# Two edge layers on 12,500 nodes, one core: tiles from slot 11, x in 14 parts from SyncE, 123 head groups, a second set of dense buffers, and the wait for all stores inside the branch

## The chip, the cores and the metric

The kernel runs on one core of a Trainium2 chip. The time is the device time of one launch in microseconds (us). The kernel before takes 1489.74 us, the median of 3 runs (1488.87 to 1492.96). The engines have their own instruction streams and meet at semaphores: TensorE (PE; PEld is its weight load), VectorE (DVE), ScalarE (ACT), GpSimd (POOL) and SyncE (SP). A "q" behind an engine's name means an instruction of its sequencer, such as the issue of a DMA. L1485 is line 1485 of the kernel.

## The reference, cut to what matters

```python
# x [12500,128]; src, dst [200000], sorted by dst; edge_attr [200000,128]; edge_weight [200000]
h    = x @ w0
agg0 = segment_sum(edge_weight[:, None] * h[src], dst, 12500)
x1   = layernorm(x + relu(agg0 + b0))
agg1 = segment_sum(edge_attr, dst, 12500)
y    = relu(concat([x1, agg1], 1) @ W1.T + b1) @ W2.T + b2
out  = layernorm(x1 + y)
```

The destinations are drawn as 12500 u^2 and sorted, so that the first nodes have many edges each and the last ones few.

## The kernel before, in words

The 200,000 edges are cut into 391 groups of 512 (128 partitions x 4). The sum over weighted rows of x is made first, and w0 is applied to the sums. There are two ways to make it.

**The last 271 groups** (all but the HEAD = 120 first) go one to a slot, i = 0 to 270. GpSimd gathers the group's rows of x with four indirect DMAs of 128 rows each (`gather`, L710) into a ring of ROWS_RING = 5 buffers; so the gathers of slot i wait until the matmuls of slot i - 5 are done (`near_ready`). SyncE loads the group's edge attributes into a ring of four, four slots ahead (`load_attr`, L627, four DMAs of 64 KB). `near` on TensorE (L1473 for the attributes, L1485 for the rows) sums over short runs of edges with one-hot matrices that VectorE makes (L779) and ScalarE weighs (L1265). ScalarE copies the result out (L1274), `place` (L1453, L1463) spreads it over a window of nodes, and VectorE adds it to the sums in `area` (L1027).

**The 120 head groups** have few nodes each. Their attribute sums ride along in slots 10 to 129 (L1479), with head attributes that SyncE loads into a ring of two: when `near` of slot i is done, SyncE issues the four attribute loads of slot i + 4 and then the head load of slot i + 2 (`load_head_attr`, L634). Their sums over x take no gather. Each head group is 4 tiles of 128 edges. For a tile, TensorE multiplies two small one-hot matrices, `lanes` and `keys` (L1498), which gives a matrix of nodes by rows of x, ScalarE copies it into `A` (L1290), VectorE adds the overlapping column (L1017), and when the tiles of a chunk (up to 64 nodes) are in, 98 pairs of matmuls, counted as 49 steps, multiply `A` with all of x, held in SBUF as `x_res` (`contract`, L1513). `A` has two halves, so that one fills while the other is multiplied. A planner (`beside`) deals tiles and products to slots: none before FIRST_TILES = 21, none in the last 10 slots, and as even a TensorE load as it can find.

**x_res** lies over the temporary planes of the setup. VectorE does the setup in slots 0 to 17 and a check in slot 19; then, in slot 20, ScalarE issues the loads of x, 6.4 MB in 4 parts and a rest (L1377, L1379), and zeroes 24 columns of `A` in two steps.

**The 33 dense units** (384 nodes each, the last 212) come when their sums are complete: `z` in slot s, then `x1_transposed` in s + 2, `hidden` in s + 3 (L1544 for the sums, L1547 for x1), `y` in s + 4 (L1557), the second residual on VectorE in s + 5, the store in s + 7. All units but the last share one set of buffers, so that they follow each other five slots apart at least. The last unit has its own.

**The end**: every engine reads a flag (are the edges spread so that the wide, slow way must be taken?) and waits for all stores before its branch on the flag. The flag is 0 here, so the branch is not taken.

## Time and profile before

| | |
|---|---|
| median of 3 runs | 1489.74 us |
| the profiled execution, its own time | 1488.46 us |
| its span, first to last instruction | 1486.7 us |
| TensorE's mean granted clock | 0.935 of 2.4 GHz |
| busy: TensorE, VectorE, ScalarE, GpSimd | 1253.3, 1050.8, 777.3, 1047.0 us |
| moved by DMA | 191.95 MB, mean 129 GB/s |

The 1.8 us between the span and the execution's own time lie outside the instructions. The profiled execution is 1.3 us shorter than the median. The busy time of GpSimd counts only the work of a gather, not the pause between two.

### The profile page before, as it was taken

To read this page: it belongs to the slowest core of one execution; us is meant where nothing else is said; L and a number is where in the kernel's file an instruction comes from. 1 tells how busy PE (TensorE), PEld (TensorE's weight loads), DVE (VectorE), ACT (ScalarE), POOL (GpSimd) and SP (SyncE) were. 2 spreads that over 40 slices of the span, in tenths; PEclk is the share of its full clock that TensorE was granted. 3 is DMA by queue.
4 is the path that set the end of the run, shared out by engine and by line. 5 is a ranking of instruction groups with operands and counts; after the bars stand their busy time and mean duration, and the time that the engine had idled before them with its cause. 6 is when DMAs were issued, how large, how long until landed. Compare 5 with 4: busy or idle time off the path is not lost.

```text
span 1486.7 us, 42761 instructions
## 1 busy us (share of the span) xinstructions
PE 1253.3 (84%) x14234; PEld 870.0 (59%) x14234; DVE 1050.8 (71%) x4419; ACT 777.3 (52%) x2317; POOL 1047.0 (70%) x1089
## 2 busy tenths in 40 slices
PE   3562889888898898888988999989998998998974
PEld 2341556656565665666656657656675676666753
DVE  5971778879887587864875886877768677665443
ACT  7520746554646355554554565564556566555331
POOL 7776677777776777777766777777777777676740
PEclk9555899999999999999999999999999999999987
DMA  6459455555555655555433444434444343333420
GB/s 194 114 146 258 139 156 151 159 150 156 151 161 141 166 157 139 159 153 160 126 97 99 112 112 115 112 103 111 113 110 114 105 110 104 100 106 95 114 80 14
DMA packets 210299, 191.95 MB, mean 129 GB/s; under 512 B 25442, under 2 KB 172752, under 8 KB 210080
## 3 DMA queue, kind: packets, MB, share of 16 engines
q1 hardware_dynamic: 170706, 109.64, 26.2%
q0 software_dynamic: 34656, 71.04, 18.0%
q10 hardware_dynamic: 4718, 8.50, 2.0%
q8 instruction: 118, 1.93, 0.6%
q14 instruction: 101, 0.83, 0.2%
HBM read 182.69 MB, written 6.40 MB: 127 GB/s over the span
## 4 chain that ended last, share of the span: by engine, by line
PE 47%; DVE 16%; DMA 12%; issue 6%; ACT 5%; POOL 5%; SPq 5%; ACTq 2%; DVEq 1%
PE chunk_ps L1513 12%; DMA head_attr<-in_attr_dram 11%; PE tile_ps L1498 11%; POOL rows L710 5%; SPq L627 5%; DVE lanes L1003 4%; PE near_ps L1473 3%; PE dense_ps L1544 3%; PE dense_ps L1547 3%; PE near_ps L1485 3%; PE dense_ps L1557 3%; PE group_ps L1463 2%; ACT big L1290 2%; DVE big L1017 2%; PE group_ps L1453 2%
## 5 line engine op out<-in xcount | busy, mean ns | idle before, releaser
L710 POOL DMA_INDIRECT rows<-in_x_dram,src_s x1083 | 1045.9, 966 | 384.7 <-issue 311.8
L1498 PE MATMUL tile_ps<-keys,lanes 128*128 128x392 bf16 (+3 forms) x2100 | 404.9, 319 | 78.9 <-DVE big L1017 47.1
L1290 ACT ACTIVATE big<-tile_ps 128x294 f32 (+4 forms) x700 | 317.1, 467 | 209.3 <-PE tile_ps L1498 173.6
L1003 DVE TENSOR_SCALAR lanes<-ramp,lane_t,parts_t 128x128 bf16<-128x128 f16 x1440 | 377.6, 337 | 2.8 <-PE tile_ps L1498 2.7
L1265 ACT ACTIVATE weighted<-onehot,weight_s 128x32 f32<-128x32 f32 x1084 | 259.0, 310 | 186.9 <-DVE onehot L779 179.0
L1513 PE MATMUL chunk_ps<-big 128*64 128x128 f32 x4312 | 317.3, 283 | 0.3 <-issue 0.3
L1498 PEld LDWEIGHTS tile_ps<-keys,lanes 128*128 128x128 bf16 x2100 | 167.5, 99 | 253.5 <-issue 84.5
L1513 PEld LDWEIGHTS chunk_ps<-big 128*64 128x64 f32 x4312 | 230.4, 137 | 86.6 <-issue 86.6
L1027 DVE TENSOR_TENSOR area<-area,group_ps 128x128 f32 (+11 forms) x271 | 87.6, 323 | 246.5 <-PE group_ps L1463 243.8
L1274 ACT ACTIVATE staged<-near_ps 128x256 f32<-128x256 f32 (+1 forms) x271 | 113.4, 418 | 219.2 <-PE near_ps L1485 218.8
L1017 DVE TENSOR_TENSOR big<-big,tile_ps 128x98 f32 x458 | 150.9, 330 | 96.4 <-ACT big L1290 84.3
L1006 DVE TENSOR_SCALAR keys<-ramp,key_t 128x196 bf16<-128x196 f16 (+7 forms) x480 | 173.9, 362 | 0.0
L1453 PE MATMUL group_ps<-places,staged 128*128 128x68 f32 (+11 forms) x542 | 105.3, 278 | 56.0 <-ACT staged L1274 54.0
L1453 PEld LDWEIGHTS group_ps<-places,staged 128*128 128x128 f32 x542 | 92.6, 201 | 83.6 <-ACT staged L1274 63.5
L1473 PE MATMUL near_ps<-attr_sb,onehot 128*32 128x128 f32 x2168 | 121.4, 298 | 5.6 <-DMA attr_sb<-in_attr_dram 5.6
L1485 PE MATMUL near_ps<-rows,weighted 128*32 128x128 f32 x2168 | 116.3, 289 | 11.4 <-DMA rows<-in_x_dram,src_s 11.4
L1463 PE MATMUL group_ps<-places,staged 128*128 128x68 f32 (+11 forms) x542 | 115.3, 296 | 0.0
L1463 PEld LDWEIGHTS group_ps<-places,staged 128*128 128x128 f32 x542 | 88.4, 205 | 0.0
L1479 PE MATMUL near_ps<-head_attr,attr_onehot 128*32 128x128 f32 x960 | 53.1, 295 | 40.9 <-DMA head_attr<-in_attr_dram 40.6
L779 DVE TENSOR_TENSOR onehot<-iota,local_s 128x128 f32<-128x128 f32 x271 | 76.6, 283 | 9.3 <-ACT area L1319 6.3
L786 DVE TENSOR_SCALAR places<-iota,place_s 128x64 f32<-128x64 f32 (+11 forms) x271 | 77.3, 285 | 0.0
L1485 PEld LDWEIGHTS near_ps<-rows,weighted 128*32 128x32 f32 x2168 | 67.5, 115 | 15.9 <-issue 7.7
(180 smaller groups left out, 1065.7 us busy)
## 6 DMA issues: line engine op xcount, KB each, us to landing
attr_sb<-in_attr_dram SPq DMA_DIRECT2D x1048, 64.0 KB
head_attr<-in_attr_dram SPq DMA_DIRECT2D x120, 256.0 KB
rows<-in_x_dram,src_s POOLq DMA_INDIRECT x1083
out_dram<-x SPq DMA_DIRECT2D x32, 192.0 KB
attr_sb<-in_attr_dram SPq DMA_DIRECT2D x8, 256.0 KB
plane_i<-in_dst_dram ACTq DMA_DIRECT2D x1, 780.0 KB, 6.7
plane_i<-in_src_dram SPq DMA_DIRECT2D x1, 780.0 KB, 6.5
plane_w<-in_weight_dram ACTq DMA_DIRECT2D x1, 780.0 KB, 9.2
```

The source lines that it names most:

```text
L710: pool.indirect_dma_start(rows[:, i % ROWS_RING, c, :], None, x, bass.IndirectOffsetOnAxis(ap=src_s[:, i, c:c + 1], axis=0)).then_inc(gath ...
L1003: V.tensor_scalar(lanes[:, k % TILE_RING, r, :], ramp[:, 0:P], lane_t[:, g, s:s + 1], parts_t[:, r, g, s:s + 1], ALU.is_equal, ALU.mult)
L1006: V.tensor_scalar(keys[:, k % TILE_RING, 0:n], ramp[:, 0:n], key_t[:, g, s:s + 1], None, ALU.is_equal).then_inc(keys_ready, 1)
L1017: V.tensor_tensor(to, to, tile_ps[first_piece[k] % TILE_BANKS][:, 0:BLOCKS], ALU.add).then_inc(tile_added, 1)
L1265: ins = S.activation(weighted[:, i % 2, s, :], onehot[:, i % 2, s, :], ACT.Copy, scale=weight_s[:, i, s:s + 1])
L1290: S.activation(A[:, half_of[c], :, bass.ds(at + (node + skip), n - skip)], product[:, :, skip:n], ACT.Copy).then_inc(tile_copied, 1)
L1453: T.matmul(group_ps[:, P:P + w], staged[:, b, 0, :], places[:, b, 0:w], start=True, stop=True)
L1463: T.matmul(group_ps[:, 0:w], staged[:, b, 1, :], places[:, b, 0:w], start=True, stop=True).then_inc(group_ready, 1)
L1473: T.matmul(near_ps[NEAR * s:NEAR * (s + 1), 0:D], onehot[:, b, s, :], attr_sb[:, i % ATTR_RING, s, :], start=True, stop=True)
L1485: ins = T.matmul(near_ps[NEAR * s:NEAR * (s + 1), D:2 * D], weighted[:, b, s, :], rows[:, i % ROWS_RING, s, :], start=True, stop=True)
L1498: ins = T.matmul(tile_ps[v % TILE_BANKS][:, 0:n * BLOCKS], lanes[:, k % TILE_RING, r, :], keys[:, k % TILE_RING, node * BLOCKS:(node + n) ...
L1513: ins = T.matmul(chunk_ps[CHUNK * k:CHUNK * (k + 1), 0:D], A[:, half_of[c], 2 * pair + k, 0:CHUNK], x_res[:, 2 * pair + k, :], start=(pair ...
```

## The change

- HEAD is 123 in place of 120: 268 slots with four gathers, 492 tiles in 23 chunks (480 in 22). A tile's width is planned with 22.5 nodes in place of 23.8 at full density; the tiles' columns come to 2496 x 98 in both kernels, in 708 pieces in place of 700.
- Tiles start in slot 11. Until slot 20 only one half of `A` fills, from the narrow tiles of the first chunk (15 tiles of 2 x 98 columns in slots 11 to 19); products start in slot 26, as before.
- The setup is in another order: VectorE's tables are ready in slot 9; the turning of the head's sources and the copies of the chunks' bases are ScalarE's; eight dependent passes over one row become one comparison and a matmul. The checks come in slots 11 to 16 and the flag in slot 19, as before.
- x is loaded by SyncE in 14 parts of 7 blocks (458 KB), in slots 9 to 13 over planes that are no longer used, and in slots 20 to 28. The first chunk's product waits part by part.
- SyncE issues a slot's head load before the attribute loads.
- A second set of dense buffers lies in `A` once the last chunk is done, and has a PSUM bank of its own for each half of `hidden`; the products with the sums (L1633) stand right behind `z` there. Units 1 and 31 use it; unit 32's own set has such banks too. `z` of the last units: 257, 260, 262, 266, 269 of 268 slots in place of 260, 265, 270, 275, 276 of 271.
- The wait for all stores stands inside the branch on all engines but SyncE, where it comes behind it.

```diff
-HEAD = 120
+HEAD = 123
+TILE_NODES = 22.5
-FIRST_TILES = 21
+FIRST_TILES = 11
+CHECKED_SLOT = 18
+X_LOAD = 7
+X_EARLY = 5
+X_SLOTS = (9, 20)
...
+    x_part_at = {X_SLOTS[0] + k if k < X_EARLY else X_SLOTS[1] + k - X_EARLY: k for k in range(X_PARTS)}
...
-                elif c is not None and h < PAIRS and left >= PAIR_COST:
+                elif c is not None and h < min(PAIRS, pairs_loaded(i)) and left >= PAIR_COST:
...
-        at += 5 if u != order[-2] else 1
+    for u in order[:-1]:
+        k = min(range(2), key=lambda k: max(open_from[k], complete(u), at + 1))
+        z_slot[u] = at = max(open_from[k], complete(u), at + 1)
+        set_of[u], open_from[k] = k, at + 5
...
+            def load_x(k):
+                if k == 0:
+                    sp.wait_ge(dst_turned, 2)
+                    sp.wait_ge(src_ready, SLOTS)
+                    sp.wait_ge(weight_ready, SLOTS)
+                    sp.wait_ge(head_dst_kept, 1)
+                    sp.wait_ge(head_src_ready, SLOTS)
+                    sp.wait_ge(head_weight_ready, SLOTS)
+                if k == X_EARLY:
+                    sp.wait_ge(temps_done, 1)
+                lo, hi = k * X_LOAD, min((k + 1) * X_LOAD, BLOCKS - 1)
+                sp.dma_start(x_res[:, lo:hi, :], x[lo * P:hi * P, :].rearrange("(h p) d -> p h d", p=P)
+                             ).then_inc(x_loaded, 16)
...
                 if i < NS:
                     sp.wait_ge(near_ready, i + 1)
+                    a = attr_of(i)
+                    if a is not None and a + HEAD_ATTR_RING < HEAD:
+                        load_head_attr(a + HEAD_ATTR_RING)
                     j = i + ATTR_RING
...
                         load_attr(j)
-                    a = attr_of(i)
-                    if a is not None and a + HEAD_ATTR_RING < HEAD:
-                        load_head_attr(a + HEAD_ATTR_RING)
+                    if i in x_part_at:
+                        load_x(x_part_at[i])
...
             wide = of_wide(pool)
-            pool.wait_ge(x2_stored, STORES)
             with pool.If(wide > 0):
+                pool.wait_ge(x2_stored, STORES)
...
-                if not u.own:
-                    wait(pe, s_ready[1], u.before)
+                wait(pe, s_ready[1], u.through)
...
+                if len(u.ps) == 4:
+                    for k in range(HALVES):
+                        hidden_from_sums(u, k)
```

**SyncE, slots 9 to 11.** First before, then now; `big` is `x_res`, and each `near_ready` begins a slot.

```order
L627 DMA attr_sb<-in_attr_dram 128x1x128 [waits near_ready]
L627 DMA attr_sb<-in_attr_dram 128x1x128 x3
L627 DMA attr_sb<-in_attr_dram 128x1x128 [waits near_ready]
L627 DMA attr_sb<-in_attr_dram 128x1x128 x3
L634 DMA head_attr<-in_attr_dram 128x512
L627 DMA attr_sb<-in_attr_dram 128x1x128 [waits near_ready]
L627 DMA attr_sb<-in_attr_dram 128x1x128 x3
L634 DMA head_attr<-in_attr_dram 128x512
```

```order
L673 DMA attr_sb<-in_attr_dram 128x1x128 [waits near_ready]
L673 DMA attr_sb<-in_attr_dram 128x1x128 x3
L701 DMA big<-in_x_dram 128x7x128 [waits head_dst_kept,head_src_ready,weight_ready,head_weight_ready,src_ready,dst_turned]
L680 DMA head_attr<-in_attr_dram 128x512 [waits near_ready]
L673 DMA attr_sb<-in_attr_dram 128x1x128 x4
L701 DMA big<-in_x_dram 128x7x128
L680 DMA head_attr<-in_attr_dram 128x512 [waits near_ready]
```

The head load has moved from behind the four attribute loads to ahead of them, and a part of x follows them.

**ScalarE, slot 20.** First before, then now; L1377 and L1379 are the loads of x, `big<-zero` zeroes columns of `A`.

```order
L1274 ACTIVATE staged<-near_ps 128x384 [waits group_ready,near_ready]
L1377 DMA big<-in_x_dram 128x24x128 [waits temps_done]
L1377 DMA big<-in_x_dram 128x24x128 x2
L1377 DMA big<-in_x_dram 128x25x128
L1379 DMA big<-in_x_dram 84x128
L1383 ACTIVATE big<-zero 128x196x12
L1265 ACTIVATE weighted<-onehot,weight_s 128x32 [waits onehot_ready]
L1265 ACTIVATE weighted<-onehot,weight_s 128x32 x3
L1274 ACTIVATE staged<-near_ps 128x384 [waits group_ready,near_ready]
L1383 ACTIVATE big<-zero 128x196x12
```

```order
L1338 ACTIVATE weighted<-onehot,weight_s 128x32 x3
L1347 ACTIVATE staged<-near_ps 128x384 [waits group_ready,near_ready]
L1433 ACTIVATE big<-zero 128x98x24 [waits temps_done]
L1363 ISA [waits tile_copied,tile_ready]
L1363 ACTIVATE big<-tile_ps 128x98
L636 TENSOR_LOAD tables
L1363 ISA [waits tile_copied,tile_ready]
L1363 ACTIVATE big<-tile_ps 128x98
L1363 ISA [waits tile_copied,tile_ready]
L1363 ACTIVATE big<-tile_ps 128x98
L1338 ACTIVATE weighted<-onehot,weight_s 128x32 [waits onehot_ready]
```

The loads of x are gone from ScalarE, and the copies of tiles (L1363) stand in this slot already.

**TensorE, after the last slot's `near`.** First before, from the last matmuls of unit 30's `y`, then now, from the last matmuls with gathered rows; `dense_ps` before is the shared set, `tile_ps` and `near_ps` now are those of units 31 and 32.

```order
L1555 MATMUL dense_ps<-bias_parts,unit_rows 128x128
L1557 MATMUL dense_ps<-w_sb,hT 128x128 x2
L1525 MATMUL dense_ps<-bias_parts,unit_rows 128x128 [waits s_ready1,sums_added]
L1526 MATMUL dense_ps<-w_sb,area 128x128
L1525 MATMUL dense_ps<-bias_parts,unit_rows 128x128
L1526 MATMUL dense_ps<-w_sb,area 128x128
L1525 MATMUL dense_ps<-bias_parts,unit_rows 128x128
L1526 MATMUL dense_ps<-w_sb,area 128x128
L1525 MATMUL tile_ps<-bias_parts,unit_rows 128x128 [waits sums_added]
L1526 MATMUL tile_ps<-w_sb,area 128x128
L1525 MATMUL tile_ps<-bias_parts,unit_rows 128x128
L1526 MATMUL tile_ps<-w_sb,area 128x128
```

```order
L1585 MATMUL near_ps<-rows,weighted 32x128 x3
L1553 MATMUL group_ps<-places,staged 128x104 [waits sums_added,place_ready,near_copied]
L1563 MATMUL group_ps<-places,staged 128x104
L1640 MATMUL tile_ps<-ident,big 128x128 [waits hT_ready,x1_ready]
L1640 MATMUL tile_ps<-ident,big 128x128 x2
L1624 MATMUL near_ps<-bias_parts,unit_rows 128x128 [waits s_ready1,sums_added]
L1625 MATMUL near_ps<-w_sb,area 128x128
L1624 MATMUL near_ps<-bias_parts,unit_rows 128x128
L1625 MATMUL near_ps<-w_sb,area 128x128
L1633 MATMUL dense_ps<-area,w_sb 128x256 x2
L1652 MATMUL tile_ps<-big,w_sb 128x384 [waits x1T_copied]
L1652 MATMUL chunk_ps<-big,w_sb 128x384 [waits x1T_copied]
```

Before, unit 31's `z` (with the wait for `s_ready1`) stood behind the whole of unit 30's `y`. Now its transposes already stand ahead of unit 32's `z`, which comes right behind the last `place` (L1553, L1563).

## Rows read from the trace of the kernel before

**Rows 1.** The page's costliest group; then a row of the waits, whole span.

```profile
L710 POOL DMA_INDIRECT rows<-in_x_dram,src_s x1083 | 1045.9, 966 | 384.7 <-issue 311.8
...
POOL rows L710 <- PE near_ps L1485: 71.9, 61, 12.8
```

**Rows 2.** GpSimd's waits for TensorE in 100:160, 160:700, 700:1200, 1200:1435 (us, times, longest).

```profile
POOL rows L710 <- PE near_ps L1485: 12.8, 1, 12.8
...
POOL rows L710 <- PE near_ps L1485: 21.3, 19, 2.3
...
POOL rows L710 <- PE near_ps L1485: 15.7, 19, 2.8
...
POOL rows L710 <- PE near_ps L1485: 22.1, 22, 2.8
```

**Rows 3.** Windows: length, busy PE, PEld, DVE, ACT, POOL, clock, DMA share, GB/s.

```profile
20.00:120.00 100.00, 58.35 (x512) 38.56 (x512) 74.07 (x252) 47.56 (x138) 76.74 (x77) 0.57 0.46 129
120.00:155.00 35.00, 6.22 (x52) 3.51 (x52) 4.48 (x20) 6.24 (x9) 17.37 (x18) 0.50 0.88 246
155.00:700.00 545.00, 481.93 (x5873) 331.61 (x5865) 416.80 (x1827) 295.56 (x885) 402.20 (x416) 0.98 0.56 154
700.00:1200.00 500.00, 466.20 (x5151) 317.26 (x5151) 379.91 (x1604) 282.81 (x855) 372.15 (x388) 0.99 0.40 111
```

**Rows 4.** Timeline around the loads of x: start, length, what, idle before.

```profile
121.98 19.90 SPq L627 DMA_DIRECT2D attr_sb<-in_attr_dram  x4
...
132.67 8.14 ACTq L1377 DMA_DIRECT2D big<-in_x_dram  x1
...
152.29 0.69 PE L1453 MATMUL group_ps<-places,staged 128*128 128x64 f32 x2 [28.05 <-ACT staged L1274]
...
155.57 0.94 POOL L710 DMA_INDIRECT rows<-in_x_dram,src_s  x1 [12.81 <-PE near_ps L1485]
```

**Rows 5.** Chain of waits, 309 to 365 us; then a wait of TensorE in 160:700.

```profile
309.35 7.83 DMA head_attr<-in_attr_dram
...
355.86 5.38 DMA head_attr<-in_attr_dram
...
364.70 6.47 DMA head_attr<-in_attr_dram
...
PE near_ps L1479 <- DMA head_attr<-in_attr_dram: 32.0, 38, 1.8
```

**Rows 6.** TensorE's groups of the page; then one piece of the chain of waits.

```profile
L1473 PE MATMUL near_ps<-attr_sb,onehot 128*32 128x128 f32 x2168 | 121.4, 298 | 5.6 <-DMA attr_sb<-in_attr_dram 5.6
...
L1463 PE MATMUL group_ps<-places,staged 128*128 128x68 f32 (+11 forms) x542 | 115.3, 296 | 0.0
...
1366.49 2.77 PE chunk_ps L1513 x48
```

**Rows 7.** Timeline of the tail.

```profile
1431.47 0.94 POOL L710 DMA_INDIRECT rows<-in_x_dram,src_s  x1 [0.30 <-issue]
...
1439.90 0.40 PE L1485 MATMUL near_ps<-rows,weighted 128*32 128x128 f32 x8
```

**Rows 8.** Chain of waits in the tail: start, length, what.

```profile
1443.27 0.28 DVE area L1027
...
1454.45 0.57 DVE s L1097
...
1460.66 0.34 DVE attr_sb L1090
...
1464.98 1.28 PE dense_ps L1547 x2
...
1476.80 0.60 DVE attr_sb L1081 x2
```

**Rows 9.** Single lines of the kernel: the branch, and the end of GpSimd's stream.

```profile
L668 SPq COMPARE_BRANCH  x1: 45/45/45, 1479.4 to 1479.4; - x1
...
L329 POOLq DRAIN  x1: 6847/6847/6847, 1479.6 to 1479.6; - x1
```

More of the change, by code:

```diff
@@ L44 @@
 WIDE = 256
-FIRST_TILES = 21
+FIRST_TILES = 11
+CHECKED_SLOT = 18
 LAST_TILES = 10
-Unit = namedtuple("Unit", "before stored need first nb sums0 sums1 x s1 x1 x1T hT x2 ps own")
+X_LOAD = 7
+X_EARLY = 5
+X_SLOTS = (9, 20)
+Unit = namedtuple("Unit", "before through stored need first nb sums0 sums1 x s1 x1 x1T hT x2 ps")
 def wait(engine, semaphore, count):
@@ L177, in build, with pairs_loaded @@
     LANE_SHARE = 3.0
+    X_PARTS = BLOCKS // X_LOAD
+    assert X_PARTS * X_LOAD == BLOCKS
+    x_part_at = {X_SLOTS[0] + k if k < X_EARLY else X_SLOTS[1] + k - X_EARLY: k for k in range(X_PARTS)}
+    def pairs_loaded(i):
+        return sum(X_LOAD for slot in x_part_at if slot <= i - 2) // 2
     LAST_SLOT = NS - LAST_TILES
@@ L1145, in _ @@
                     keep_bases()
+                    find_laps()
                 if i == 4:
@@ L1527, in z, with hidden_from_sums @@
                 ins.then_inc(z_ready, 1)
+                if len(u.ps) == 4:
+                    for k in range(HALVES):
+                        hidden_from_sums(u, k)
+            def hidden_from_sums(u, k):
+                T.matmul(hidden_bank(u, k), w1_sb[:, 1, k * P:(k + 1) * P], u.sums1, start=True, stop=False)
             def x1_transposed(u):
                 pe.wait_ge(x1_ready, u.before + 1)
-                if not u.own:
-                    wait(pe, hT_ready, HALVES * u.before)
+                wait(pe, hT_ready, HALVES * u.through)
                 for c in range(u.nb):
```

247 lines of the change are left out of this document (145 added, 102 removed).

## The prediction

> **What bounds the kernel now.** I read the page's list of groups first, then the waits of each engine, then both again by stretches, and last the timeline at the two places where GpSimd or TensorE stands still: the loads of x and the tail.
>
> TensorE is the busiest engine, but it does not set the pace alone. GpSimd's gathers are one group of 1083, busy 1045.9 us, with 311.8 us of pauses in which it waited for nothing [rows 1]. That is 1357.7 us, 1.2536 us a gather and 5.01 us a slot of four. Only 71.9 us more went by in waits for TensorE, because the ring of five was full. The last gather starts at 1431.47 us and takes 0.94 [rows 7]: 1432.4 = 2.8 (the first gather's start) + 1357.7 + 71.9. So up to 1432.4 us GpSimd is the clock of the program, and the rest, 54.3 us to 1486.7, is a tail. I sum these two parts separately.
>
> The 71.9 us fall into four parts: 12.8 in one piece at 155 us, 21.3 between 160 and 700 us (the head slots), 15.7 up to 1200, 22.1 after it [rows 2]. The first is the load of x: ScalarE issues it in pieces of up to 8.14 us while its copies stand behind them, TensorE is idle for 28.05 us, and the ring swallows about 15 of them [rows 4]. In the head slots TensorE is busy 481.93 of 545 us, about 4.7 us a slot, and from 700 to 1200 us 466.20 of 500 [rows 3]. It is nearly full there and passes its peaks on to GpSimd. In the head slots a second loop is about as slow as the gathers: the head load issued after slot i must land before the end of slot i + 2. A landing takes 5.38 to 7.83 us, and from one such issue to the next on the chain are 8.84 us (355.86 to 364.70) with the shortest landing [rows 5]; with 7.83 it is 11.3 us, against 10.03 that two slots of gathers take. TensorE is idle for 32.0 us in this way [rows 5].
>
> **Three slots fewer.** 12 gathers x 1.2536 = 15.0 us come off GpSimd's own pace: 1071 x 1.2536 = 1342.6, so the last gather ends at 2.8 + 1342.6 + waits = 1345.4 + waits. TensorE pays for it: the added chunk has 196 matmuls, 48 of them in 2.77 us [rows 6], so 11.3 us; three slots fewer take away 3 x (8 + 8 near and 2 + 2 place matmuls at about 0.45, 0.45, 0.43 and 0.43 us, from 121.4 / 271 and 115.3 / 271 [rows 6], the other two being alike) = 5.3 us; three more head groups add about 1.4. The tiles' columns are the same. Sum: +7.4 us of TensorE's work on a program that is 15 us shorter.
>
> **The load of x.** With it off ScalarE the piece of 12.8 us goes. It comes back on SyncE: 25 blocks took 8.14 us to issue with the queues full, so 7 blocks take 2.3 us, beside about 2.3 to 3.9 for the attributes and 0.5 for the head: 5.1 to 6.7 us in 14 slots of 5.0. Between 120 and 155 us four attribute issues took 19.90 us [rows 4], but 1.6 MB at a time stood ahead of them. Now 458 KB a slot add 90 GB/s to 129, and the stretch with the loads moved 246 [rows 3]. Attributes are fetched four slots ahead, heads are issued first. I take 0; the bounds are 0 and 14 x 1.7 = 24 us of delay, of which GpSimd feels only what exceeds the ring's 18 (below): 6 us.
>
> The ring rule of the Trainium skill speaks against any gain in transfer. Its page "DMA: Bandwidth & Descriptors", section "Rules for kernel authors", says that spreading DMAs over the issuing engines doesn't help the bandwidth, since all use the same 16 DMA engines, and saves only issue time. The trace agrees in so far as the bytes are the same and the DMA share was 0.88; by the rule alone the move is worth nothing in transfer, and the sum takes only ScalarE's freed time.
>
> **The head load first.** Its issue moves ahead of four issues. The loop is then landing, 0.75 us of TensorE and 0.1 to 1.4 us of issue, so 6.2 to 10.0 us for two slots, below 10.03. What is late next is TensorE's own work at the peaks of the dense units. Of the 21.3 us I leave 3. Bounds: 0, and 21.3 if the landings grow by what now stands in the queue from the slot before.
>
> **Tiles from slot 11, setup.** VectorE is busy 74 us in the 100 us of slots 2 to 20 [rows 3]. About 13 us leave it (turns and copies for ScalarE, the passes over one row); 15 narrow tiles come, an estimated 1.4 us each (three lanes, a key and an add at 0.3 or less). That is 82 of 100, and it fits. In these slots TensorE is at 0.57 of its clock and busy 58 us [rows 3], so 15 tiles of about 0.5 us (3 x 196 columns at 1.2 GHz) fit too. When a slot is late here nobody waits until TensorE is five slots behind: 25 us less the 7 between a gather's start and its use, 18 us of reserve. In the kernel before the load of x ate that reserve and TensorE ran without one ever since; now it should enter slot 30 with all of it. That matters after 700 us: the waits of 15.7 + 22.1 = 37.8, plus 7.4 of new work, less 18 of reserve, are 27. Between the dense units the reserve can grow again, so I take 17. Bounds: 0 and 45.
>
> So GpSimd's waits are 3 + 17 = 20, and its last gather ends at 1365.4.
>
> **The tail.** After 1432.4 TensorE ends its last near matmuls at 1440.3 [rows 7], 7.9 us later, because unit 30's `hidden` stood before them; the last sums are added at 1443.55 [rows 8], 3.3 us on. Unit 31 then waits for unit 30's second residual at 1454.45, and from there units 31 and 32 together need 22.9 us until 1477.4 [rows 8]. Stores and branch: 2.0 us, to 1479.4 [rows 9]. Now the wait for unit 30 (10.9 us) goes, as unit 31 has another set and its `z` is three slots earlier. Of the 22.9 us, 6.2 lay between 1454.45 and unit 32's first residual at 1460.66 [rows 8]; unit 32's `z` alone is under 1, so 5.3 go; one pair of sums products per half of `hidden`, 2 x 1.28 [rows 8], is done ahead; and VectorE's last steps for unit 31 partly pass beneath unit 32's. 22.9 - 5.3 - 2.6 = 15; I take 14. Bounds: 10 (one unit of two blocks alone) and 22.9. The first 7.9 stay, since unit 30's `y` and unit 31's `z` stand between the last near groups now.
>
> **The wait inside the branch.** The branch comes at 1479.4, when the stores have landed, and then GpSimd's DRAIN takes 6847 ns [rows 9]; the other engines wait for it. Now GpSimd branches right after its last gather and drains under the dense units; SyncE alone waits for the stores. 6.8 us go, 0.2 remain. If the stream's end drains for something that only the stores bring, nothing goes.
>
> A rule of the Trainium skill says otherwise. "VectorE: DVE Perf Modes", section "The DRAIN you can't avoid", has a DRAIN at the end of a program that takes about 12 ns on all five engines. ScalarE's or SyncE's may be so; GpSimd's here is 6847 ns [rows 9], and the measurement decides. By the rule there would be nothing to hide, and the sum would be 6.8 us higher.
>
> Tail: 7.9 + 3.3 + 14 + 2.0 + 0.2 = 27.4 for 54.3.
>
> **Sum.** 1365.4 + 27.4 = 1392.8 us of span; plus 1.8 outside it (1488.46 - 1486.7) 1394.6. The profiled execution was 1.3 below the median of the runs, so the prediction for the median is 1396 us, 6.3% below 1489.7.
>
> **Rivals.**
> 1. GpSimd waits as before. Only the hole at the load of x goes; the head slots find another limit as slow, and the late slots, now with more of TensorE's work, stay at the edge. For: TensorE is at 93% from 700 to 1200 us. Against: the 32.0 us for heads. Waits 71.9 - 12.8 = 59.1: 1345.4 + 59.1 + 27.4 + 3.1 = 1435 us.
> 2. TensorE never holds GpSimd up. Waits 2, and a tail of 22, because the last near matmuls no longer lag: 1369.4 + 3.1 = 1372.5. For: the reserve. Against: the same 93%.
> 3. The DRAIN stays on the path (it drains for the stores): 1396 + 6.8 = 1403.
> 4. Slower than before: TensorE stays at 1.2 GHz. Thin work in slots 11 to 20 neither raises the clock nor leaves a hole behind which dense work begins. At full clock a slot is 4.7 us of TensorE; at half up to 9.4, 4.4 more than GpSimd's 5.0. It decides from 1494 on, 98 us above my sum, so 22 slots beyond the four that the reserve covers: the clock would have to stay low until slot 47. For: it is at 0.50 up to 155 us. Against: from 155 us on, with tiles in every slot, it is at 0.98 [rows 3], and slots from 21 on have the same tiles in both kernels.
>
> **How the numbers follow.** My case 0.60, rival 1 0.16, rival 2 0.12, rival 3 0.05, rival 4 0.05, and 0.02 for a loss elsewhere that cancels the gain. A measurement of this kernel can tell 0.3% (4.5 us) from no change. Faster 0.93, same 0.02, slower 0.05. Range: down to rival 2, 1371; up to near rival 1, 1430. The likeliest case alone, with waits of 8 to 35 and a tail of 23 to 32, has 1379 to 1415.
>
> **What would show it.** GpSimd's waits for TensorE near 20 us in all and none near 120 to 155 us; 1071 gathers at 1.25 us, the last ending near 1365; the wait of TensorE for head attributes below 10 us; ScalarE without DMA issues of x; unit 31's `z` before the last gather lands; GpSimd's DRAIN before the last store. I am wrong if GpSimd's waits after 700 us stay at 38 or more, if SyncE's issues in slots 20 to 28 stretch beyond a slot, or if the clock stays at 0.50 past 170 us.

## The result, and the profile after

The changed kernel takes 1434.98 us, the median of 4 runs (1433.05 to 1436.72), against 1490.49 for the kernel before in the same job (1488.87 to 1492.96). The ratio is 0.9626, 95% interval 0.9606 to 0.9645: 55.5 us faster. Forecast were 94 us less (1396) and a range from 1371 to 1430. The direction was right, and the time lies 5 us outside the range. 1435 is also the number of rival 1, whose reason is judged below.

The page of the profiled execution (span 1432.4 us), its first part and three of its groups; then a view of the single lines at the end of the program:

```profile
PE 1245.8 (87%) x14428; PEld 879.1 (61%) x14428; DVE 1052.0 (73%) x4435; ACT 780.0 (54%) x2347; POOL 1038.4 (72%) x1077
...
PEclk9558899999999999999999999999999999999997
...
L777 POOL DMA_INDIRECT rows<-in_x_dram,src_s x1071 | 1037.2, 968 | 359.3 <-issue 311.8
L1598 PE MATMUL tile_ps<-keys,lanes 128*128 128x392 bf16 (+3 forms) x2124 | 404.3, 316 | 100.1 <-DVE big L1094 52.0
...
L1613 PE MATMUL chunk_ps<-big 128*64 128x128 f32 x4508 | 329.3, 283 | 0.0
```

```profile
L352 POOLq DRAIN  x1: 11582/11582/11582, 1392.6 to 1392.6; - x1
...
L352 SPq COMPARE_BRANCH  x1: 38/38/38, 1432.0 to 1432.0; - x1
```

The gathers [rows 1] are 12 fewer, each as long as before. GpSimd's DRAIN, which stood behind the last store [rows 9], now begins at 1392.6 us. GpSimd's waits for TensorE, by the view of waits in the stretches 120:160, 160:700, 700:1200 and 1200:1435 (us, times, longest), answer to [rows 2]:

```profile
POOL rows L777 <- PE near_ps L1585: 0.3, 1, 0.3
...
POOL rows L777 <- PE near_ps L1585: 11.2, 11, 2.5
...
POOL rows L777 <- PE near_ps L1585: 11.8, 12, 1.7
...
POOL rows L777 <- PE near_ps L1585: 21.7, 20, 4.4
```

In all they are 45.9 us, for 71.9 before. The piece at the load of x is gone, the head slots halved, and after 700 us hardly anything changed: 33.5 for 37.8. The windows of [rows 3] read so now (length, busy PE, PEld, DVE, ACT, POOL, clock, DMA share, GB/s):

```profile
20.00:120.00 100.00, 61.71 (x568) 41.58 (x568) 80.16 (x286) 64.06 (x193) 76.53 (x78) 0.64 0.53 149
120.00:155.00 35.00, 26.40 (x249) 15.30 (x251) 23.61 (x100) 19.66 (x55) 26.45 (x29) 0.84 0.72 198
155.00:700.00 545.00, 488.78 (x6115) 346.60 (x6112) 428.56 (x1883) 291.43 (x885) 409.24 (x420) 0.99 0.57 161
700.00:1200.00 500.00, 469.02 (x5258) 325.15 (x5257) 367.80 (x1538) 280.48 (x846) 373.75 (x388) 1.00 0.39 108
```

The second row is the hole that is filled: TensorE is busy 26.4 of 35 us for 6.22. The last two rows show no slack gained. TensorE's waits in 160:700, where [rows 5] had 32.0 us for head attributes:

```profile
PE tile_ps L1598 <- DVE big L1094: 23.2, 20, 2.4
PE tile_ps L1598 <- DVE keys L1083: 15.6, 21, 1.3
PE near_ps L1579 <- DMA head_attr<-in_attr_dram: 8.2, 7, 1.8
PE tile_ps L1598 <- ACT big L1363: 6.6, 9, 1.6
```

The wait for head attributes fell by 23.8 us here. Over the whole program it is 20.7 us, for 40.6 before: 14.4 of it now lie in 100:185, where the late parts of x are loaded, so the sign that the prediction named (below 10 us) holds only behind them. In its place the tiles wait for VectorE: for its sums in `big` 23.2 for 14.0 us before, and for the keys and lanes of the next tile 15.6 for 7.2. The timeline of the tail answers to [rows 7, 8] (start, length, what, idle before it):

```profile
1397.36 0.94 POOL L777 DMA_INDIRECT rows<-in_x_dram,src_s  x1 [0.30 <-issue]
...
1405.55 0.40 PE L1585 MATMUL near_ps<-rows,weighted 128*32 128x128 f32 x8
...
1405.80 0.55 DVE L1173 TENSOR_TENSOR s<-dense_ps,x 128x384 f32<-128x384 f32 x1
1407.32 0.53 DVE L1166 SCALAR_TENSOR_TENSOR big<-tile_ps,big 128x384 f32<-128x384 f32 x1
...
1411.64 0.90 PE L1640 MATMUL tile_ps<-ident,big 128*128 128x128 f32 x3 [4.50 <-DVE big L1158]
...
1428.35 0.60 DVE L1158 TENSOR_SCALAR attr_sb<-attr_sb,moments,deviation 128x128 f32<-128x128 f32 x2
```

The last gather ends at 1398.3 us, 34.1 earlier, and the rest is 34.1 us for 54.3.

### The profile page after: what moved, and what is told of

Its sections match the earlier page's. It is cut to its first block, busy times and chain, and to the rows that moved or that the text cites. A ratio compares the mean times of both kernels' runs of the same rounds, so it can differ in the third digit from the quotient of the medians.

```text
span 1432.4 us, 43232 instructions
## 1 busy us (share of the span) xinstructions
PE 1245.8 (87%) x14428; PEld 879.1 (61%) x14428; DVE 1052.0 (73%) x4435; ACT 780.0 (54%) x2347; POOL 1038.4 (72%) x1077
## 4 chain that ended last, share of the span: by engine, by line
PE 48%; DVE 24%; ACT 9%; issue 6%; SPq 4%; DMA 4%; DVEq 3%; ACTq 1%
PE chunk_ps L1613 13%; PE tile_ps L1598 10%; DVE lanes L1080 7%; DMA head_attr<-in_attr_dram 4%; DVE big L1094 4%; PE near_ps L1573 3%; DVE keys L1083 3%; PE dense_ps L1633 3%; SPq L673 3%; ACT big L1363 3%; PE dense_ps L1662 3%; PE dense_ps L1652 3%; PE group_ps L1563 3%; PE group_ps L1553 2%; PE near_ps L1585 2%
## 5 line engine op out<-in xcount | busy, mean ns | idle before, releaser
L777 POOL DMA_INDIRECT rows<-in_x_dram,src_s x1071 | 1037.2, 968 | 359.3 <-issue 311.8
L1363 ACT ACTIVATE big<-tile_ps 128x294 f32 (+3 forms) x708 | 315.8, 460 | 219.0 <-PE tile_ps L1598 181.7
L1080 DVE TENSOR_SCALAR lanes<-ramp,lane_t,parts_t 128x128 bf16<-128x128 f16 x1476 | 387.8, 334 | 0.8 <-issue 0.4
L1613 PE MATMUL chunk_ps<-big 128*64 128x128 f32 x4508 | 329.3, 283 | 0.0
L1613 PEld LDWEIGHTS chunk_ps<-big 128*64 128x64 f32 x4508 | 242.1, 138 | 87.7 <-issue 87.2
L1083 DVE TENSOR_SCALAR keys<-ramp,key_t 128x196 bf16<-128x196 f16 (+7 forms) x492 | 177.1, 360 | 0.0
L1553 PE MATMUL group_ps<-places,staged 128*128 128x64 f32 (+11 forms) x536 | 102.5, 275 | 26.8 <-ACT staged L1347 25.9
L1573 PE MATMUL near_ps<-attr_sb,onehot 128*32 128x128 f32 x2144 | 118.4, 294 | 5.2 <-DMA attr_sb<-in_attr_dram 5.2
L1553 PEld LDWEIGHTS group_ps<-places,staged 128*128 128x128 f32 x536 | 90.5, 199 | 52.3 <-ACT staged L1347 33.4
L1585 PE MATMUL near_ps<-rows,weighted 128*32 128x128 f32 x2144 | 113.3, 285 | 5.2 <-DMA rows<-in_x_dram,src_s 5.2
L1563 PE MATMUL group_ps<-places,staged 128*128 128x64 f32 (+11 forms) x536 | 112.3, 293 | 0.0
L1563 PEld LDWEIGHTS group_ps<-places,staged 128*128 128x128 f32 x536 | 85.5, 201 | 0.0
L1579 PE MATMUL near_ps<-head_attr,attr_onehot 128*32 128x128 f32 x984 | 53.0, 289 | 20.9 <-DMA head_attr<-in_attr_dram 20.7
```

What stands on the lines that cost most here:

```text
L777: pool.indirect_dma_start(rows[:, i % ROWS_RING, c, :], None, x, bass.IndirectOffsetOnAxis(ap=src_s[:, i, c:c + 1], axis=0)).then_inc(gath ...
L1080: V.tensor_scalar(lanes[:, k % TILE_RING, r, :], ramp[:, 0:P], lane_t[:, g, s:s + 1], parts_t[:, r, g, s:s + 1], ALU.is_equal, ALU.mult)
L1083: V.tensor_scalar(keys[:, k % TILE_RING, 0:n], ramp[:, 0:n], key_t[:, g, s:s + 1], None, ALU.is_equal).then_inc(keys_ready, 1)
L1363: S.activation(A[:, half_of[c], :, bass.ds(at + (node + skip), n - skip)], product[:, :, skip:n], ACT.Copy).then_inc(tile_copied, 1)
L1553: T.matmul(group_ps[:, P:P + w], staged[:, b, 0, :], places[:, b, 0:w], start=True, stop=True)
L1563: T.matmul(group_ps[:, 0:w], staged[:, b, 1, :], places[:, b, 0:w], start=True, stop=True).then_inc(group_ready, 1)
```

## The experiments

Where a kernel is one of before, that is said; all others are the changed kernel with the edit shown. The five runs that leave work out (gathers, products, lanes) are single executions; the kernel before took from 1483.33 to 1494.30 us in 17 executions, the changed one from 1433.05 to 1436.72 in 4. Its time is compared with 1434.98 us, that of the kernel before with its median in the same job.

### Is GpSimd's pace the clock?

The first run takes a quarter of the gathers away.

```diff
-                for c in range(SLOTS):
+                for c in range(SLOTS - 1):
                     if lines(i, c):
                         pool.indirect_dma_start(...)
```

> The changed kernel, but GpSimd gathers only three of a group's four sets of rows, and TensorE reads the third set twice; nothing else is left out. Theory A (two bounds side by side): a gather costs GpSimd 1.273 us, pause included, so 804 of them need 1023 us and GpSimd no longer holds anything up. TensorE, with 1246 us of busy time and its own waits for ScalarE and VectorE, then sets the time alone, at about 4.95 us a slot: span 1360 to 1385 for 1432. Theory B (TensorE and the engines it waits for already set the slots and GpSimd only follows): less than 15 us go, span 1417 or more. Theory C (GpSimd alone is the bound): TensorE's busy time of 1246 us is the floor and the span goes to 1300 or less.

1427.66 us. The view of GpSimd's waits:

```profile
POOL rows L777 <- PE near_ps L1585: 430.7, 239, 7.0
POOL rows L777 <- issue: 171.6, 563, 0.3
```

267 gathers, 335 us of GpSimd's work, went, and 7 us came back; GpSimd waits out the rest. TensorE's stream is nearly as slow as GpSimd, whatever GpSimd does. The same edit in the kernel before:

> The kernel before, with the fourth of every four gathers left out (its product reads the third's rows again; output differs): 812 gathers for 1083. Theory A, of the prediction: GpSimd's gathers are the clock (1.2536 us each, 5.01 a slot), so the time falls until TensorE's own work is the limit (busy 1253 of 1487 us): 1350 to 1400 us. Theory B, from the kernel after, where the same cut gave 6.5 us: TensorE's stream with its own waits on VectorE, ScalarE and loads sets the slots before the change too, and GpSimd follows: 1478 to 1488 us, with GpSimd's waits for TensorE grown from 72 to some 400 us.

1476.49 us for 1489.52: 13 us, and 6.8 below the shortest of the 17 executions. So the step from which the prediction was summed ("GpSimd is the clock of the program") did not hold before the change either. The next run takes work from TensorE instead, half of the products of the chunks.

```diff
-                    for k in range(2):
+                    for k in range(2 if pair % 2 == 0 else 0):
```

> The changed kernel, but every second of the 49 steps of each chunk's product is left out, so that TensorE has 150 to 165 us less to do. Theory A: GpSimd's gathers stay at 1.273 us each, pauses included, its waits for TensorE fall from 46 us to under 8, and the last gather ends at 3 + 1363 + under 8 = 1366 to 1374, the span is 1400 to 1408. The prediction's pace of 1.2536 us a gather would give a last gather at 1346 to 1354 and a span of 1380 to 1388. Theory B (TensorE sets the slots): the time falls until another engine holds, and if that is GpSimd, the numbers are those of theory A; if VectorE's tiles hold (DVE 1052 us busy in both), the span stays above 1415.

1407.14 us. TensorE's waits (first two) and GpSimd's (last):

```profile
PE tile_ps L1598 <- DVE big L1094: 59.5, 59, 2.4
PE tile_ps L1598 <- DVE keys L1083: 58.8, 53, 2.2
```

```profile
POOL rows L777 <- PE near_ps L1585: 22.6, 37, 2.5
```

The matmuls of the chunks are busy for 197.6 us in place of 329.3. The mean granted clock fell from 0.958 to 0.930 and other matmuls took longer, so TensorE's busy time fell by 94 us only, where 150 to 165 were expected. Of these 94 us 28 reach the end. TensorE's busy time is no clock by itself either: the waits for keys doubled, from 29.9 to 58.8. That points to VectorE, and two runs take the lanes of the tiles from it (group L1080, 387.8 us); VectorE's busy time falls from 1052.0 to 753.7 and 757.6 us by that.

```diff
-                for r in range(PARTS):
+                for r in range(PARTS if k < TILE_RING else 0):
                     V.tensor_scalar(lanes[:, k % TILE_RING, r, :], ramp[:, 0:P], lane_t[:, g, s:s + 1],
```

With three of four gathers:

> The kernel after with three of four gathers, as in the first run (1427.7 us), and in addition with the three lanes of a tile made for the first four tiles only, so that VectorE has some 384 of its 388 us of lanes less (output differs); the keys are made as before. If VectorE's work stands behind TensorE's waits, the waits for keys (31.9 us) and most of those for the sums in big (54.8) go: 1340 to 1375. If TensorE's own instructions set the slots: 1400 to 1428.

1371.91 us, 55.8 below the run with three gathers. With all gathers:

> The kernel after with all four gathers, and the lanes of a tile made for the first four tiles only (VectorE has some 384 us less to do; output differs). Theory B (TensorE with VectorE sets the slots, GpSimd only follows): 1375 to 1390, as in the run with both left out (1371.9). Theory D (two bounds side by side: GpSimd's own pace is 1.27 us a gather, 1363 us in all, TensorE's side is nearly as slow): GpSimd takes over, its waits for TensorE shrink below 15 us, last gather near 1375: 1400 to 1410.

1390.81 us, 44.2 below the changed kernel: between the ranges of theory B (to 1390) and theory D (from 1400), and above the 1371.9 without the gathers. GpSimd's waits below 15 us are theory D's: here GpSimd does become the clock. Its group of gathers, and then its waits for TensorE:

```profile
L777 POOL DMA_INDIRECT rows<-in_x_dram,src_s x1071 | 1023.0, 955 | 330.9 <-issue 318.8 <-PE near_ps L1585 10.8 <-DMA src_s<-in_src_dram 1.2
```

1023.0 + 318.8 = 1341.8 us, and with the first gather's start at 3.0 the last one ends at 3.0 + 1341.8 + 10.8 = 1355.6 by this sum, at 1355.7 in the timeline. That is the prediction's formula with other waits: its pace (1342.6) was right, its 20 us of waits are what a kernel with more than a quarter of VectorE's busy time removed comes near to. When the last `near` ends in the five kernels, from their timelines (us; in brackets against the changed kernel):

| | all gathers | three of four |
|---|---|---|
| changed kernel | 1405.9 | 1399.3 (-6.6) |
| half of the products | 1379.6 (-26.3) | |
| lanes made once | 1363.6 (-42.3) | 1345.0 (-60.9) |

A quarter of the gathers costs 6.6 us while VectorE is loaded and 18.6 when it is not. So the slots are set by the loop of TensorE's tiles with VectorE (keys and lanes in, sums out), and GpSimd's bound lies some 40 us below. That holds from slot 40 on: at slot 36 the kernel without lanes and with all gathers is only 0.7 us ahead of the changed one, at slot 60 it is 9.5, at slot 100 17.7 and at the end 42.3. VectorE is busy for only 73% of the span: its work counts not by that share but because TensorE, which has 13% left, stops at each late tile.

### The head load

The kernel before with the order of the two loads changed:

```diff
+                    a = attr_of(i)
+                    if a is not None and a + HEAD_ATTR_RING < HEAD:
+                        load_head_attr(a + HEAD_ATTR_RING)
                     j = i + ATTR_RING
...
-                    a = attr_of(i)
-                    if a is not None and a + HEAD_ATTR_RING < HEAD:
-                        load_head_attr(a + HEAD_ATTR_RING)
```

> The kernel before with the head group's load issued ahead of the four attribute loads of the same slot. Theory A: GpSimd's waits of the head slots go, 18 of 21 us: 1472. Theory B: TensorE's 32 us of waits for head attributes fall to about 8 (as after the change), and since its stream is the clock most of it reaches the end: 1466 to 1474. Both expect a fall; rival C: the waits move to GpSimd's rows or to the attributes of the stream, which now land later: under 8 us.

1468.74 us, ratio 0.9848 (0.9822 to 0.9874): 20.8 us. TensorE's and GpSimd's waits in 160:700:

```profile
PE near_ps L1479 <- DMA head_attr<-in_attr_dram: 15.3, 20, 1.4
```

```profile
POOL rows L710 <- PE near_ps L1485: 4.7, 7, 2.2
```

This is theory B's range, and 3 us below theory A's number: TensorE's 32.0 us fell to 15.3, and 16.6 us of GpSimd's 21.3 went. The two are not told apart by this run. The reverse in the changed kernel:

> The kernel after with the head group's load issued behind the four attribute loads again. Before the change this order cost 20.8 us. Theory D (one loop, load to near matmuls, sets the head slots whatever else there is): +15 to +20, 1450 to 1455. Rival: VectorE's tiles set the head slots now, the loads wait for nobody: under +8, below 1443.

1457.38 us, 22.4 slower, a little more than the 15 to 20 expected. The waits in 160:700 come back, 24.2 us for head attributes and 35.2 of GpSimd for TensorE. The step is worth the same in both kernels and is the largest single one.

### The load of x

All of x from ScalarE in slot 20, in four parts and a rest, as before:

```diff
-                    if i in x_part_at:
-                        load_x(x_part_at[i])
...
                 if i == X_SLOTS[1]:
                     act.wait_ge(temps_done, 1)
+                    for part in range(4):
+                        lo, hi = (BLOCKS - 1) * part // 4, (BLOCKS - 1) * (part + 1) // 4
+                        S.dma_start(x_res[:, lo:hi, :], ...).then_inc(x_loaded, 16)
...
```

> The kernel after, with all of x issued by ScalarE in slot 20 in four pieces, as in the kernel before. Theory A (GpSimd is the clock): the piece of 12.8 us of GpSimd's waits comes back and nothing else: 1448. Theory B (TensorE's stream is the clock): the hole of 28 us in TensorE's work comes back; 3 to 8 us of it only replace waits for head attributes and SyncE's long issues that slots 20 to 30 have now: 1455 to 1463. Rival C: with tiles from slot 11 the hole falls where TensorE has work in hand: under 1440.

1445.90 us (1442.08 to 1448.55): 10.9 us. Timeline, where ScalarE issues:

```profile
126.33 7.99 ACTq L1477 DMA_DIRECT2D big<-in_x_dram  x1
134.79 7.66 ACTq L1477 DMA_DIRECT2D big<-in_x_dram  x1
142.48 7.98 ACTq L1479 DMA_DIRECT2D big<-in_x_dram  x1
154.43 3.37 PE L1601 MATMUL tile_ps<-keys,lanes 128*128 128x392 bf16 x9 [32.70 <-DVE keys L1081]
```

The hole of 32.7 us is back, and at slot 24 this kernel is 29.6 us behind the changed one. At slot 36 it is 14.8 behind, and so it stays: after a hole TensorE has rows and attributes in hand and catches up, until its work and GpSimd's are the same distance apart as ever. (The profiled execution took 1448.55 us, 14.4 more than the changed kernel's profiled one; by the medians it is 10.9.) The hole of 32.7 us costs 10.9 in all; GpSimd's longest wait was 17.7. Theory B (1455 to 1463) falls here, and the prediction's 12.8 is near.

The other side of that step is SyncE's part. Here ScalarE issues the nine late parts, one to a slot:

```diff
-                    if i in x_part_at:
+                    if i in x_part_at and x_part_at[i] < X_EARLY:
...
+                if i in x_part_at and x_part_at[i] >= X_EARLY:
+                    k = x_part_at[i]
+                    S.dma_start(x_res[:, lo:hi, :], ...).then_inc(x_late[k - X_EARLY], 16)
```

> The changed kernel with the nine late parts of x (slots 20 to 28) issued by ScalarE, one a slot, in place of SyncE. Theory: SyncE's issues of one slot fall from 6.3 us to 4.8, the slots 20 to 28 keep up with the gathers, and TensorE is 10 to 14 us behind at slot 30 in place of 21. Of these 8 us GpSimd gets back only what its waits near slots 41 to 44, 59, 71 and 72 were, since later TensorE is behind again: 4 to 9 us faster, 1426 to 1431. Rival 1 (the reserve is worth its full size to the end): 12 us or more. Rival 2 (clock and dense tiles eat the reserve at slots 20 to 40, not SyncE): within 2 us of the changed kernel.

1436.76 us (1435.1 to 1437.29): no gain, as rival 2 had it, where the theory had 4 to 9 us. SyncE's time for a slot did not get shorter. Its head loads eight slots apart, and four attribute loads between them, first of the changed kernel, then of this one:

```profile
124.68 1.51 SPq L680 DMA_DIRECT2D head_attr<-in_attr_dram  x1
...
146.47 3.05 SPq L673 DMA_DIRECT2D attr_sb<-in_attr_dram  x4
...
178.81 0.36 SPq L680 DMA_DIRECT2D head_attr<-in_attr_dram  x1
```

```profile
124.84 2.14 SPq L681 DMA_DIRECT2D head_attr<-in_attr_dram  x1
...
148.12 4.55 SPq L674 DMA_DIRECT2D attr_sb<-in_attr_dram  x4
...
179.16 1.53 SPq L681 DMA_DIRECT2D head_attr<-in_attr_dram  x1
```

That is 54.1 and 54.3 us, 6.8 us a slot in both, and SyncE issues without a pause: with the parts of x gone, its attribute loads take longer. So SyncE's issues do stretch beyond a slot of gathers, which was one of the prediction's signs of being wrong. TensorE's wait in 100:185 of the changed kernel:

```profile
PE near_ps L1579 <- DMA head_attr<-in_attr_dram: 14.4, 12, 2.3
```

At slot 20 the last `near` of a slot comes 9.8 us after its first gather, at slot 30 it comes 21.0 us after it. GpSimd waited 0.3 us for this in 120:160, so the 0 of the sum held for GpSimd; but more than half of the reserve of 18 us was used up here. What that costs later is not shown, since no run leaves these loads out.

Beside this row stands a rule of the Trainium skill ("DMA: Bandwidth & Descriptors", section "Rules for kernel authors"): another issuing engine saves issue time and gives no bandwidth. The two runs agree on the bandwidth: what the move of x to SyncE brought is ScalarE's time, and nine of the parts back on ScalarE, one to a slot, brought nothing. The issue time that the rule speaks of was not saved here, at 6.8 us a slot in both.

### Three slots fewer, alone

The kernel before with `HEAD = 123`.

> The kernel before with 123 head groups for 120, so three slots and 12 gathers fewer, one chunk more; loads, buffers and tail unchanged. Theory A, of the prediction: 12 x 1.2536 = 15.0 us come off, less about 4 to 7 by which TensorE's added chunk makes GpSimd wait: 1480 to 1484. Theory B: TensorE's stream is the clock, and it gets 7.4 us more work while nothing of its is saved but the waits that belong to three slots (233 us of idle over 271 slots, 2.6 us): 1490 to 1497.

1489.73 us, ratio 1.0001 (0.9986 to 1.0015): just below theory B's range and far from theory A's. Yet the last `near` ends at 1431.9 us for 1440.3, 8.4 us earlier; by the prediction's terms (-15.0 for GpSimd, +7.4 for TensorE) it would be 7.6. The tail takes it back: the last `z` stay in slots 270, 275 and 276 of the program, since one set of buffers spaces them by five, and those slots now lie behind the last group. With one set the tail is 53.4 us long behind the last `near`, for 46.4 (1486.7 less 1440.3). So a shorter stream did not pay with one set; that the second set makes it pay is likely, but no run has the second set with HEAD = 120.

### The second set, and the wait in the branch

The changed kernel with one set of buffers for all units but the last, `z` again five slots apart:

```diff
-        k = min(range(2), key=lambda k: max(open_from[k], complete(u), at + 1))
+        k = 0
...
```

> The changed kernel without the second set of dense buffers: all units but the last share the first set and follow each other five slots apart, the last one has its own as before; the last z slots are 257, 262, 267, 272, 273. My theory: the last gather ends where it did (1398 us, plus or minus 3), and the tail grows from 34 by what the chain of unit 31 behind unit 30 costs, 16 to 20 us: 1.1% to 1.4% slower, median near 1453. Rival: the tail is set by VectorE's and ScalarE's queue of small steps for two units either way, and only 5 us or less are lost (1440).

1445.16 us (1442.3 to 1445.76): 10.2 us, between theory and rival. And the kernel before with the five waits inside the branch, SyncE's own copied behind it:

```diff
-            pool.wait_ge(x2_stored, STORES)
             with pool.If(wide > 0):
+                pool.wait_ge(x2_stored, STORES)
```

> The kernel before with the five waits for the last store moved inside the branch (SyncE's stays as well). As predicted: GpSimd's DRAIN of 6.8 us goes beneath the dense units and the time falls by 6.8 us, to 1483. Rival: the DRAIN waits for the stores or another engine's end takes its place: less than 2 us.

1483.92 us for 1489.52, ratio 0.9957 (0.9937 to 0.9977): 5.6 us, and the predicted 6.8 lies within the interval (3.4 to 9.4 us). The last gather, and single lines at the end:

```profile
1436.19 0.94 POOL L711 DMA_INDIRECT rows<-in_x_dram,src_s  x1 [0.30 <-issue]
...
L329 POOLq DRAIN  x1: 12042/12042/12042, 1431.9 to 1431.9; - x1
...
L329 ACTq DRAIN  x1: 13/13/13, 1481.9 to 1481.9; - x1
L329 DVEq DRAIN  x1: 61/61/61, 1482.7 to 1482.7; - x1
L329 SPq COMPARE_BRANCH  x1: 38/38/38, 1484.7 to 1484.7; - x1
```

GpSimd's DRAIN begins before the stores of the last units and ends beneath them, at 1443.9. The Trainium skill ("VectorE: DVE Perf Modes", section "The DRAIN you can't avoid") gives about 12 ns for the DRAINs that the runtime puts ahead of and behind a program. The DRAINs here stand on a line of the kernel, and the prediction took them for the same; no run shows whether they are. ScalarE's 13 ns are near that figure, VectorE's 61 and GpSimd's 12042 are not.

### Tiles from slot 15

```diff
-FIRST_TILES = 11
+FIRST_TILES = 15
```

> The kernel after, with tiles from slot 15 instead of 11. Theory A: tiles are placed elsewhere and GpSimd sets the pace: within 2 us of 1435. Theory B: the tiles of slots 11 to 14, which use time that TensorE and VectorE have free at the start, come on top of full slots; about 15 tiles at half a microsecond of TensorE and 1.4 of VectorE each: 1439 to 1445.

1428.63 us, ratio 0.9581 (0.9564 to 0.9597): 6.4 us faster than tiles from slot 11. Neither theory had that. Windows of 120:250, first of the changed kernel, then of this one:

```profile
120.00:250.00 130.00, 107.25 (x1220) 72.38 (x1220) 96.89 (x424) 65.59 (x198) 95.74 (x100) 0.91 0.63 176
```

```profile
120.00:250.00 130.00, 107.04 (x1298) 72.53 (x1299) 98.55 (x434) 66.72 (x202) 97.72 (x102) 0.96 0.64 180
```

In the same busy time TensorE does 78 matmuls more, at a granted clock of 0.96 for 0.91. By slot 36 this kernel is 3.2 us ahead, by slot 70 it is 6.8, and then nothing more is gained. The first piece goes with the clock; the second falls in 330 to 400 us, where the waits for VectorE's sums and keys are 3.4 us for 8.1 (the same chunks meet other slots). The clock of 120:250 goes with the start of the tiles in the other kernels too (0.89 to 0.92 in four more with tiles from slot 11 that leave no work out and have the loads of x spread, 0.95 in the last run below), but with the lanes left out and three of four gathers it is 0.97 with tiles from slot 11. So the thin tiles of slots 11 to 14 alone do not decide it, and why it is lower behind them wasn't tried.

### The tail

In the tail VectorE adds the last group's sums behind the norms of units 30 and 31, and ScalarE makes unit 32's deviation behind unit 31's relus. Both go first here (`norms()` makes the norms of both units, and stood ahead of the add):

```diff
+                if i != NS:
+                    norms()
                 j = i - 1
...
+                if i == NS:
+                    norms()
...
+                if i >= NS and i - 1 in unit_at:
+                    deviate(0, unit(unit_at[i - 1]))
                 if i - 3 in unit_at:
                     copy_x1T(unit(unit_at[i - 3]))
```

> The kernel after with a different order in two places of the tail: after the last slot VectorE adds the last group's sums before the norms of units 30 and 31 (the add stood 2.1 us behind them), and ScalarE makes the deviation of unit 32 before the relus of unit 31 (it stood 3.3 us behind them). From the trace: the add 2 us earlier and the deviation 3 us, less what the norms of unit 31 now start later (0.4): 3 to 5 us, 1430 to 1432. Rival: unit 31 becomes the end of the chain, under 1.5 us. The main part stays.

1435.60 us: nothing, where 3 to 5 us were expected. The deviation comes 2.9 us earlier (1415.23 for 1418.12), and unit 32's x1 with it, but its transposes stand on TensorE behind unit 31's `y`. The rival was right: the chain is unit 31's, and it starts with the wait of 4.50 us in the timeline above. Unit 31's first sums were ready on TensorE when VectorE stood waiting for the last group but one. So, with tiles from slot 15 as well:

```diff
+                if i == NS - 1:
+                    residual_0(unit(unit_at[i - 1]))
+                    norm_0(unit(unit_at[i - 1]))
                 j = i - 1
...
+                if i == NS:
+                    norm_1(unit(unit_at[i - 6]))
...
+                if i == NS - 1:
+                    deviate(0, unit(unit_at[i - 1]))
                 if i < NS:
                     copy_near(i)
```

> The kernel after with tiles from slot 15 (measured alone 1428.6), and in the last two slots unit 31's first residual and norm on VectorE and its deviation on ScalarE ahead of the steps that wait for the last two groups. In the trace of after unit 31's transposed x1 waits 4.5 us behind the last group for VectorE's norm, and all later steps of units 31 and 32 hang on it: 3.5 to 4.5 us off the tail, 1424 to 1425.5. Rival: unit 30's last steps, now behind, or the last group's sums take over: 1427 to 1429.

1421.83 us (1417.61 to 1424.28, 5 runs), ratio 0.9536 (0.9509 to 0.9563) to the kernel before: 13 us below the changed kernel. The timeline:

```profile
1395.80 0.56 DVE L1166 SCALAR_TENSOR_TENSOR big<-tile_ps,big 128x384 f32<-128x384 f32 x1 [1.09 <-PE tile_ps L1638]
...
1400.69 0.49 PE L1653 MATMUL tile_ps<-ident,big 128*128 128x128 f32 x3
```

Unit 31's residual starts 3.4 us ahead of the last `near` (1399.2), its transposes wait no more, and from the end of the last `near` to the end of the span are 20.8 us for 26.4. These 5.6 us are more than the 3.5 to 4.5 expected. The transposes start 4.7 us sooner behind the last `near`, and the rest goes with the clock. Two windows, of the changed kernel and of this one:

```profile
1411.00:1418.00 7.00, 5.97 (x17) 4.21 (x17) 2.02 (x9) 1.43 (x3) 0.00 (x0) 0.57 0.10 30
```

```profile
1400.00:1406.00 6.00, 4.27 (x24) 3.04 (x25) 4.28 (x20) 2.02 (x6) 0.00 (x0) 1.00 0.23 68
```

In the changed kernel TensorE stood nearly still for the 5 us before, and its matmuls from unit 31's transposes to the first layer of `hidden` then took 6.0 us at a granted clock of 0.57; here they took 3.8 us at 1.00. From the transposes to the end of the span it is 0.9 us less.

## Why the prediction was wrong, point by point

- **"Up to 1432.4 us GpSimd is the clock."** This step failed. The sum was 2.8 + own pace + waits, which always adds up, but it was used as if the waits were small corrections to a pace that GpSimd sets. A quarter fewer gathers gain 13 us before and 7 after. The tiles' loop of TensorE and VectorE sets the slots, GpSimd is a second bound close behind.
- **Pace:** 1342.6 us forecast, 1037.2 + 311.8 = 1349.0 measured, and 1341.8 where GpSimd is free of TensorE. Right within 6.4.
- **Waits:** 20 forecast, 45.9 measured; with the pace this is the main part's whole miss, 1398.3 for 1365.4. By pieces: load of x 0 forecast, 0.3 measured, right. Head slots 3 and 11.2: the load went as predicted, and the tiles' waits for VectorE, 17.6 us more in 160:700, came in its place. After 700 us 17 and 33.5: the reserve that the removed hole was to leave is gone long before. In the timelines a slot's last `near` comes 9.8 us after its first gather at slot 20, 21.0 at slot 30 and 28.7 at slot 40: the reserve is used up between these, at first while SyncE issues without a pause, then by full slots, and not by a hole. Up to there VectorE is not the reason, since without the lanes the distance at slot 36 is 25.1 for 25.4. Behind it VectorE is: without the lanes the distance is 16.0 at slot 60 (22.3 with them), and the waits after 700 us are 3.3.
- **Three slots fewer:** -7.6 net forecast for the main part, -8.4 measured in the kernel before. Right, but worth nothing there in the time. The added chunk cost TensorE 12.0 us (329.3 less 317.3) for 11.3.
- **The load of x:** -12.8 forecast, -10.9 measured. SyncE's part was put at 0: GpSimd waited 0.3 us for it, but TensorE fell 11.2 us further behind the gathers from slot 20 to slot 30, at 6.8 us of issues a slot (the prediction had 5.1 to 6.7 and took the delay as nothing).
- **The head load first:** -18.3 forecast, -20.8 before and -22.4 after. Right; that it is the largest step could be seen in [rows 5].
- **Tiles from slot 11 "fit":** they fit, and cost 6.4 us against slot 15. The prediction weighed the clock (rival 4) only as a disaster; a granted clock of 0.91 for 0.96 in 120:250 goes with the first half of the 6.4 us.
- **The tail:** 27.4 forecast, 34.1 measured, for 54.3. The first 7.9 are 7.6 (1398.3 to 1405.9), the DRAIN went (-6.8 forecast, -5.6 measured). Off were the steps in between: the last sums come 6.0 us after the last `near`, not 3.3, since VectorE's norms of units 30 and 31 stood ahead of them (by itself that costs nothing: with the sums first the time stayed), and from there to the last stores it is 20.1 instead of 14 + 2.0, because unit 31 had not been done "beneath": its residual stood on VectorE behind the wait for a group. I had looked at TensorE's order there, not at VectorE's. The last run gives 5.6 of these 6.7 us back.
- **The rivals.** Rival 1 had the number by luck, by errors that cancel. It said that the head slots would be as slow and waits 59.1; they were 45.9, and the tail was longer by 6.7 and the pace by 6.4. Its reason, that TensorE stays at the edge with more work, is nearest to what happened. Rival 2 (no waits) is what only the kernel without lanes comes near to. Rival 3 is refuted: the DRAIN needs nothing of the stores. Rival 4 is not what happened: the clock is at 0.99 from 155 us on.
- **The sum of single edits:** -20.8 (head), -10.9 (x), -10.2 (second set), -5.6 (wait), 0 (three slots) and +6.4 (tiles from 11) make -41.1 of -55.5. The 14.4 that are left belong to no edit measured alone. The 8.4 us that three slots gain in the main part, once the tail can use them, are likely one piece; the planner's other new numbers and the new order of the setup were not separated.

## What to carry to other kernels

A formula "own pace plus waits" fits any engine that is fed through a ring, and does not make it the clock. Before summing by it, ask what its waits are for and whether the other side has slack at all: TensorE at 93% after 700 us, with 78.9 us of idle time before its tiles, said no. The row of the page of before that shows it:

```profile
L1498 PE MATMUL tile_ps<-keys,lanes 128*128 128x392 bf16 (+3 forms) x2100 | 404.9, 319 | 78.9 <-DVE big L1017 47.1
```

Where a unit's steps sit in program order on four engines, look at what each step stands behind on all of them, VectorE first, before calling it hidden. And a stretch in which one engine stands still need not cost its length: of TensorE's 32.7 us here 10.9 reached the end, since it had work in hand and caught up.

## Not expected of the hardware

GpSimd's DRAIN at the end took 6.85 us where it began 47 us after the last gather [rows 9]. It took 11.6 and 12.0 us where it began at 1392.6 and 1431.9 us, 4.8 and 4.3 us ahead of the last gather's start; counted from the last gather's end it is 5.9 and 6.8 us, so its length behind the gathers hardly changes. Beneath the last units no other engine waits for it. And TensorE's granted clock between 120 and 250 us was 0.91 with thin tiles from slot 11 on and 0.96 with tiles from slot 15; in the tail it was 0.57 behind a pause and 1.00 without it.
